# A routed stage moved into the program block of the stages ahead of it, one batch at a time

**Profile.** One profiled execution on the slowest core, in us unless ns is written; L12 is line 12 of the kernel. 1 busy time (PEld: TensorE's weight loads), 2 busy tenths in 40 slices (PEclk: granted clock), 3 DMA queues, 4 the chain that ended last, 5 costly groups with the idle time before them and its releaser, 6 DMA issues. The chain is left out here.

```text
span 959.3 us, 10351 instructions
## 1 busy us (share of the span) xinstructions
PE 859.4 (90%) x3540; PEld 586.2 (61%) x3540; DVE 708.3 (74%) x1035; ACT 615.4 (64%) x803; POOL 37.4 (4%) x46
## 2 busy tenths in 40 slices
PE   5889999979999999998998999999899966858782
PEld 4557787747777766776676777765444423647540
DVE  4787868797879889886889958898979863655135
ACT  4887866797688888677588666775667542112223
POOL 0000000000000000000000000012001120000021
PEclk9989999989999999999999999999999996986695
DMA  5200100020001011000003000000000003000002
GB/s 210 89 0 1 44 1 0 1 88 0 1 1 44 1 51 38 0 1 18 0 1 132 1 22 1 23 1 0 1 2 1 1 1 132 1 0 1 0 1 87
DMA packets 10362, 23.94 MB, mean 25 GB/s; under 512 B 1182, under 2 KB 2120, under 8 KB 9544
## 3 DMA queue, kind: packets, MB, share of 16 engines
q1 hardware_dynamic: 8936, 20.88, 6.4%
q10 hardware_dynamic: 1376, 2.41, 0.7%
HBM read 21.19 MB, written 2.10 MB: 24 GB/s over the span
## 5 line engine op out<-in xcount | busy, mean ns | idle before, releaser
L872 PE MATMUL bank<-x1l,W1h 128*128 128x512 f32 x256 | 111.9, 437 | 1.6 <-DVE x1l L710 1.5
L872 PE MATMUL bank<-hl,W2h 128*128 128x512 f32 x256 | 111.8, 437 | 0.0
L505 ACT ACTIVATE HF<-bank,allvec 128x512 f32<-128x512 f32 x128 | 82.6, 686 | 41.7 <-PE bank L874 31.0
L873 PE MATMUL bank<-x1h,W1l 128*128 128x512 f32 x256 | 101.6, 397 | 0.0
L874 PE MATMUL bank<-x1h,W1h 128*128 128x512 f32 x256 | 101.5, 397 | 0.0
L873 PE MATMUL bank<-hh,W2l 128*128 128x512 f32 x256 | 101.2, 395 | 0.0
L874 PE MATMUL bank<-hh,W2h 128*128 128x512 f32 x256 | 101.1, 395 | 0.0
L872 PE MATMUL bank<-xl,WAh 128*128 128x512 f32 x192 | 85.9, 447 | 16.9 <-DVE WAl L609 11.0
L585 ACT ACT_TABLE_LOAD x76 | 97.5, 1283 | 1.3
L722 DVE TENSOR_TENSOR hl<-HF,hh 128x1024 fp32r<-128x1024 f32 x64 | 79.4, 1241 | 2.2
L873 PE MATMUL bank<-xh,WAl 128*128 128x512 f32 x192 | 77.1, 402 | 0.0
(11 more groups left out here) (236 smaller groups left out, 1661.5 us busy)
## 6 DMA issues: line engine op xcount, KB each, us to landing
stgB<-w SPq DMA_DIRECT2D x8, 512.0 KB, 5.0
stgB<-w SPq DMA_DIRECT2D x4, 1024.0 KB, 4.8
stgA<-w_qkvo SPq DMA_DIRECT2D x12, 256.0 KB, 4.3
XF<-x_t ACTq DMA_DIRECT2D x4, 512.0 KB, 10.0
c_B<-x_t SPq DMA_DIRECT2D x4, 512.0 KB, 3.9
out_t<-f_R SPq DMA_DIRECT2D x4, 512.0 KB, 2.8
f_W<-f_w SPq DMA_DIRECT2D x1, 1364.0 KB
c_W<-cw SPq DMA_DIRECT2D x1, 1024.0 KB, 4.8
```

The source lines that it names most:

```text
L505: act.activation(HF[:, j % 2, f % 2], slot(f"U{f}", L, t), ACT.Gelu_apprx_tanh, bias=col(L, "b1", f)).then_inc(S["h"], 1)
L872: pe.matmul(out, wh, l, start=start, stop=False)
L873: pe.matmul(out, wl, h, start=False, stop=False)
```

**Old kernel.**

| | before |
|---|---|
| time, median of 3 | 965.6 us (962.2 to 966.05) |
| the profiled execution's own time | 961.01 us |
| its span | 959.3 us |
| TensorE (PE) busy | 859.4 us, 90% |
| VectorE (DVE) busy | 708.3 us, 74% |
| ScalarE (ACT) busy | 615.4 us, 64% |
| GpSimd (POOL) busy | 37.4 us, 4% |
| mean granted TensorE clock | 0.947 |

**Reference program.**

```python
x = _layernorm(x + _L0_attn_ref(x, ...))          # 4 layers: linear attention + FFN of 1024, gelu
x = _layernorm(x + _L0_xattn_ref(x, ctx, ...))    # cross attention to 77 keys, 16 heads of 16
x = _layernorm(x + _L0_ffn_ref(x, ...))           # the routed block:

scores = x @ w_router                             # one score for each token
_, idx = jax.lax.top_k(scores, CAP)               # the best 128 of 1024 tokens, in each batch
x_sel = jnp.take_along_axis(x, idx[:, :, None], axis=1)
h = rmsnorm(x_sel, g1)
q, k, v = (h @ W_qkv.T) ...                       # 16 heads of 16
att = softmax(where(mask, -inf, q k^T / 4)); o = att v
x_attn = o @ W_out.T
h2 = rmsnorm(x_sel + x_attn, g2)
x_ff = silu(h2 @ W1.T) * (h2 @ W2.T) @ W3.T       # 682 wide
out = x.at[idx].set(x_sel + x_attn + x_ff)
```

**Modification.** The routed stage has no block any more: its steps, named "f.", stand in the same step lists as those of the layers and the cross attention, and take banks from the same list of eight. Each batch goes through the routed part by itself (128 columns rather than 256), behind its own two cross tiles. The buffers of the routed part lie over buffers of the earlier stages that are finished, so each first use waits for the last use of what lay there. The orders of the layers and the cross attention are new lists as well, with the same steps. Semaphores of several events are joined into one counter, and the block that cleared semaphores is gone. The causal mask is added by TensorE (products with the identity into the score banks), the scores take two halves of 64 partitions, and the softmax sums come from a product of their own. The loads of the routed weights wait for the last products of the fourth layer.

```diff
 PE_ORDER                                   # its end, of the new list
+    c.den:11 c.pv:11 c.s:21 c.fifth:20 c.t:20 f.sc:00 f.tx:00 f.tx:01 c.t:21 c.s:22 c.s:23 c.o:10 c.s:24 c.t:22
...
+    c.var1:10 c.t:27 c.s:31 c.s:32 c.s:33 c.den:21 c.pv:21 f.tx:02 f.tx:03 f.sc:01 c.s:34 c.fifth:30 c.t:30
+    f.col:00 c.t:31 c.t:32 c.t:33 c.s:35 c.s:36 c.s:37 c.den:30 c.fifth:31 c.t:34 c.pv:30 c.t:35 c.t:36 c.t:37
+    f.rank:00 c.o:20 c.den:31 c.pv:31 c.o:21 f.rank:01 f.rank:02 f.rank:03 f.rank:04 f.rank:05 c.mean1:20
+    f.rank:06 f.rank:07 c.o:30 f.oh:00 c.o:31 c.var1:20 f.ga:00 c.mean1:30 f.ms:00 f.tx:10 f.tx:11 f.sc:10
+    f.qk:00 c.var1:30 f.v:00 f.mask:00 f.s:00 f.mask:01 f.sc:11 f.tx:12 f.tx:13 f.s:01 f.tp:00 f.col:10 f.pv:00
+    f.tp:01 f.rank:10 f.pv:01 f.rank:11 f.rank:12 f.ao:00 f.rank:13 f.rank:14 f.ms:01 f.rank:15 f.rank:16
+    f.f1:00 f.f2:00 f.f1:01 f.f2:01 f.rank:17 f.dn:00 f.oh:10 f.sct:00 f.sct:01 f.sct:02 f.ga:10 f.sct:03
+    f.mean:00 f.ms:10 f.mean:01 f.qk:10 f.var:00 f.v:10 f.mask:10 f.var:01 f.s:10 f.mask:11 f.s:11 f.tp:10
+    f.pv:10 f.tp:11 f.pv:11 f.ao:10 f.ms:11 f.f1:10 f.f2:10 f.f1:11 f.f2:11 f.dn:10 f.sct:10 f.sct:11 f.sct:12
+    f.sct:13 f.mean:02 f.mean:03 f.var:02 f.var:03
 DVE_ORDER                                  # its end
+    c.r1:10 c.r1:11 ... c.sub:33 c.sub:34
+    f.cmp:00 c.sub:35 c.sub:36 c.sub:37 c.cx:30 f.cmp:01 f.cmp:02 f.cmp:03 c.r1:20 f.cmp:04 f.cmp:05 c.cx:31
+    c.r1:21 f.cmp:06 f.cmp:07 c.xc1:20 f.oht:00 c.r1:30 c.r1:31 c.norm1:20 c.xc1:30 f.h:00 f.kv:00 c.norm1:30
+    f.max:00 f.max:01 f.pt:00 f.cmp:10 f.o:00 f.pt:01 f.cmp:11 f.cmp:12 f.o:01 f.cmp:13 f.cmp:14 f.x1:00
+    f.cmp:15 f.cmp:16 f.h:01 f.cmp:17 f.g:00 f.g:01 f.oht:10 f.add:00 ...
...
+    ahead.append(over(work[b], 0, f"f_ahead{b}", [P, ST, SEQ], BF16))       # over HF, xh
+    xN.append(over(tokens[b], 0, f"f_xN{b}", [P, ST, D]))                   # over hl, Ek
+    OHT.append(over("Q", 8192 + b * 4096, f"f_OHT{b}", [P, SEQ]))
...
     @block.sync
+        after(sp, "u_mm", LAST)
+        sp.dma_start(Wqkv[:, :, :].rearrange("p k n -> p (k n)"), f_qkv).then_inc(s_fw, 16)
+        after(sp, "d_mm", LAST)
+        sp.dma_start(fvec[:, :, :].rearrange("p v c -> p (v c)"), fvecs).then_inc(s_fw, 16)
...
     @block.tensor, routed_step
+            if step == "rank":
+                fafter(pe, "cmp", b, min(1 + 3 * (n + 1), 3 * ST))
+                ps = two("f.rank", b, 0)
...
+            if step == "mask":
+                for g in range(2):
+                    for h in range(HB):
+                        pe.matmul(two("f.mask", b, n)[:, g, h * P:(h + 1) * P], ident[:, :], causal[:, :], start=(h == 0),
+                                  stop=False)
+            if step == "s":
+                for g in range(2):
+                    r = slice(g * HALF, (g + 1) * HALF)
+                    mm = pe.matmul(two("f.mask", b, n)[:, g], sm["q"][r, n],
+                                   KBf[b][r, n].rearrange("p h k -> p (h k)"), start=False, stop=True)
...
 def program
-            trunk_stage(nc, trunk_sem, stage, XF, ...)
-        semaphores_reset(nc, own)
-        routed_stage(nc, sem, XF, ...)
+        program_stage(nc, sem, ctx, XF, ...)
```

More of the change, by code:

```diff
@@ L159 @@
 LAST = LAYERS * TILES - 1
+CAP = SEQ // 8
+assert CAP == P
+ST = SEQ // P
+DFF = D * 4 * 2 // 3
+DC = -(-DFF // P)
+NEG = -1e30
 LAYER_BANK_STEPS = (*(w + c for w in "KVQO" for c in "01"), *(f"U{f}" for f in range(FC)), "mean1", "mean2", "var1",
@@ L164 @@
                                             "den", "pv", "o"))
-TWO_BANKS = ("D0", "c.s")
-JOBS = [x for x in PE_ORDER if x[0] in LAYER_BANK_STEPS + CROSS_BANK_STEPS]
+ROUTED_BANK_STEPS = tuple("f." + s for s in ("sc", "tx", "col", "rank", "oh", "ga", "ms", "qk", "v", "mask", "tp", "pv", "ao",
+                                             "f1", "f2", "dn", "sct", "mean", "var"))
+TWO_BANKS = ("D0", "c.s", "f.rank", "f.oh", "f.mask", "f.tp")
+JOBS = [x for x in PE_ORDER if x[0] in LAYER_BANK_STEPS + CROSS_BANK_STEPS + ROUTED_BANK_STEPS
+        and (x[0] != "f.rank" or x[2] == 0)]
 assert len(JOBS) == len(BANKS)
@@ L258, in trunk_stage, with series @@
-    for k in "12":
-        for kind in ("r", "rs", "mean_mm", "xc", "sq", "ss", "var_mm", "newton", "rstd", "y"):
-            per_unit[kind + k] = 1
-        per_unit["guess" + k] = 3
-    S = {n: sem("l_" + n) for n in per_unit}
+    def series(first, shift, parts):
+        out = []
+        for name, shape, dt in parts:
+            out.append(over(first, shift, name, shape, dt))
+            shift += bytes_of(shape, dt)
+        return out
+    Wqkv = over("W1h", 10240, "f_Wqkv", [P, KC, 3 * D])
@@ new lines, in program_stage @@
+    ahead, Pf, PTf, final, xN, Rf, fsm, fmore, Srow, sg, OH, KBf, OHT = ([] for _ in range(13))
+    for b in range(BATCH):
+        ahead.append(over(work[b], 0, f"f_ahead{b}", [P, ST, SEQ], BF16))
+        Pf.append(over(work[b], 0, f"f_P{b}", [P, 2, HC, P]))
+        PTf.append(over(work[b], 8192, f"f_PT{b}", [P, 2, HC, P]))
+        final.append(series(work[b], 0, ((f"f_RS{b}", [P, TW], F32), (f"f_SQ{b}", [P, KC, TW], F32),
+                                         (f"f_SS{b}", [P, TW], F32), (f"f_Z0{b}", [P, TW], F32),
+                                         (f"f_Z2{b}", [P, TW], F32))))
+        xN.append(over(tokens[b], 0, f"f_xN{b}", [P, ST, D]))
+        Rf.append(over(tokens[b], 0, f"f_R{b}", [P, BT, KC, TW]))
+        fsm.append(dict(zip(("xs", "sq", "y0", "y2", "h", "q", "VE", "VO", "oT"), series(small[b], 0, [
+            (f"f_{n}{b}", [P, P] if n in ("y0", "y2") else [P, KC, P], F32)
+            for n in ("xs", "sq", "y0", "y2", "h", "q", "VE", "VO", "oT")]))))
+        fmore.append(dict(zip(("x1", "dN", "tie", "scol", "mx", "rec"), series(more[b], 0, (
+            (f"f_x1{b}", [P, KC, P], F32), (f"f_dN{b}", [P, D], F32), (f"f_tie{b}", [P, ST, P], BF16),
+            (f"f_scol{b}", [P, ST], F32), (f"f_mx{b}", [P, KC, HC], F32), (f"f_rec{b}", [P, KC, P], F32))))))
+        Srow.append(over(row[b][0], row[b][1], f"f_Srow{b}", [P, SEQ]))
+        sg.append(over(row[b][0], row[b][1], f"f_sg{b}", [P, DC, P]))
+        OH.append(over("Q", b * 4096, f"f_OH{b}", [P, ST, P]))
+        KBf.append(over("Q", b * 4096, f"f_KB{b}", [P, KC, HB, P]))
+        OHT.append(over("Q", 8192 + b * 4096, f"f_OHT{b}", [P, SEQ]))
@@ new lines, in program_stage, with declare @@
+    for k in "12":
+        events.update({"r" + k: (("r" + k, 1), ("rs" + k, 1)), "mean_mm" + k: (1,), "xc" + k: (1,), "sq" + k: (1,),
+                       "ss" + k: (1,), "var_mm" + k: (1,), "guess" + k: (3,),
+                       "y" + k: (("newton" + k, 1), ("rstd" + k, 1), ("y" + k, 1), (("x1", "xnew")[int(k) - 1], 2))})
+    def declare(prefix, events):
+        sems, at = {}, {}
+        for group, parts in events.items():
+            parts = [(group, p) if isinstance(p, int) else p for p in parts]
+            handle = sem(prefix + group)
+            total, base = sum(n for _, n in parts), 0
+            for name, n in parts:
+                sems[name], at[name] = handle, (total, base, n)
+                base += n
+        return sems, at
@@ L263, in trunk_stage @@
+    S, AT = declare("l_", events)
     WPARTS = ("k", "v", "q", "1a", "1b", "2")
@@ new lines, in program_stage, with fafter, fslot @@
+    FS, FAT = declare("f_", routed_events)
+    s_fw, s_fk, s_out = sem("f_w"), sem("f_k"), sem("f_st")
+    FK = 9
+    def fafter(eng, name, b, n=None):
+        total, base, e = FAT[name]
+        if b >= 0:
+            eng.wait_ge(FS[name], total * b + base + (e if n is None else n))
+    def fslot(step, b, n):
+        return bank[:, BANK_OF["f." + step, b, n]]
+    ROUTED_RELEASE = {"sc": ("srow", 1), "tx": ("xn", 1), "col": ("cmp", 1), "rank": ("oht", 1), "oh": ("oh", 1),
+                      "ga": ("sq", 1), "ms": ("h", 1), "qk": ("kb", 2), "v": ("vm", 2), "mask": ("max", 2),
+                      "tp": ("ptv", 1), "pv": ("o", 2), "ao": ("x1", 1), "f1": ("sil", 1), "f2": ("g", 1), "dn": ("dn", 1),
+                      "sct": ("r", 1), "mean": ("xc", 1), "var": ("out", 1)}
@@ L299, in tile_slice, with routed_released @@
+    def routed_released(eng, step, b, n):
+        name, k = ROUTED_RELEASE[step]
+        each = {"ms": 4, "mask": 2, "pv": 2, "var": 3}.get(step, 1)
+        if step in ("mean", "var"):
+            b, n = n // BT, n % BT
+        fafter(eng, name, b, each * n + k)
+        if step == "tp":
+            fafter(eng, "pta", b, n + 1)
     def tile_slice(t):
@@ L580, in cross_step, with routed_step @@
                 act.activation(dy[:, ch % 2], dy[:, ch % 2], ACT.Exp, scale=-1.0).then_inc(CS["dinv"], 1)
+        def routed_step(step, b, n):
+            sm, mo = fsm[b], fmore[b]
+            if step == "srow":
+                cafter(act, ("norm0", "norm1")[b], TILES - 1)
+                fafter(act, "sc_mm", b, n + 1)
```

(254 more changed lines are left out.)

898 lines of the change are left out of this document (296 added, 602 removed).

**After the run.** Faster: a run takes 7.5% less time than it did.

The changed kernel takes 892.0 us (median of 4 runs, 890.9 to 892.7); the kernel before took 963.9 us beside it. The ratio is 0.9255, with a 95% interval of 0.9224 to 0.9285. The profiled execution has a span of 889.4 us, 69.9 us less than the 959.3 us of before; the mean granted clock of TensorE rose from 0.947 to 0.983.

A forecast was written before the change was run, and what follows sets the result against it. The prediction took one dependent routed chain, with no engine as limit, to bound the last 160 us. It summed 790 + 54 + 50 + 22 = 916 us of span, some 4 us more as time: 920 us, range 892 to 948.

The forecast's parts named there:

- What bounds the end: Last 160 us: no engine is the limit; the routed stage is one dependent chain, starting once the last cross tile is normalised.
- 33 us of ranking leave the path: Routed stage: batch 0's scoring and ranking fall into the 30 us tail of the cross attention, so 33 us leave the path.
- The middle runs twice, 54 and 50 us in place of 89: Routed stage, gather to feed-forward product: run once per batch, 54 us and then 50 us in place of 89 us.
- Batch 0's part would be slowed, as it shares VectorE with batch 1's comparisons: Middle of batch 0: it shares VectorE with batch 1's comparisons, an added cost within the 54 us; no separate size given.
- A tail of 22 in place of 38 us: Final tiles of the routed stage: the tail holds two tiles rather than four, about 22 us in place of 38.
- The new order of the layers counted as nothing: Layers, where TensorE is nearly full already: the new order of steps gives nothing, give or take 10 us.
- batch 0's ranking to end at 790 us: End of the cross attention: batch 0's ranking ends at about 790 us, counted from the last unit's maximum at 767.5 us.
- 5 us for the scores and transposes put ahead of the maximum on TensorE: Cross attention, before batch 0's ranking: scores and transposes put ahead on TensorE add some 5 us.
- 17 us for the comparisons: Batch 0's ranking, after the last unit's maximum: comparisons mixed with the remaining cross steps take some 17 us.
- TensorE has little to do in the tail: End of the cross attention before the change, last unit's maximum to last write of XF: 30 us with little TensorE work.

**Why the prediction was nearly right, and what it missed.**

The kernel went from 963.9 to 892.0 us. I predicted 920 us, with a range of 892 to 948 us: the way was right, and the measured time lies on the lower end of the range, with single runs on both sides of it (890.9 to 892.7 us). That it still lies inside is luck: the new lists alone moved the point from which I counted by 20 us, twice what I had allowed for them.

The main cause is overlap. With the same routed steps put behind the cross attention, and batch 1 behind batch 0, the kernel takes 965.0 us and nothing is gained; letting batch 1's ranking and batch 0's final tiles run under the other batch takes it to 929.7 us, and letting batch 0's ranking run in the tail of the cross attention takes it to 892.0 us. The new lists of the layers and the cross attention add about 14 us of gain, and the routed chain itself became about 20 us longer, not shorter.

- **What bounds the end.** The prediction read the last 160 us as one dependent chain that begins when the last cross tile is normalised. This held: when only the lists of the layers and the cross attention were changed, the cross attention ended 13.9 us earlier, and the routed stage behind it kept its length, 161.3 us against 161.6.
- **33 us of ranking leave the path.** Right. Put back behind the cross attention, batch 0's ranking alone costs 18.9 us, and its one-hot matrix comes 34 us later; the rest of the loss is the lead of 19 us by which it now ends before the cross attention does, less 4 us by which the cross attention ends sooner without it. With batch 1's ranking and batch 0's final tiles put back between the two middles, they cost 39.6 us there.
- **The middle runs twice, 54 and 50 us in place of 89.** Measured: 50.2 and 49.2 us, 10 us more than 89 in all where I had counted 15. One batch's chain with nothing beside it takes 51.2 and 47.1 us, at granted clocks of 0.80 and 0.89; the 89 us were at 0.75. So going one by one is a cost by itself, as I had said. How much of it is the halved columns is open: the new chain also has the mask and the softmax sums on TensorE, and no run took these apart.
- **Batch 0's part would be slowed, as it shares VectorE with batch 1's comparisons.** On balance it was not: with batch 1's steps taken out from beside it, batch 0's middle took 53.5 us, and not less than the 50.2 us that it takes with them. The prediction had no term for TensorE's clock, which was 0.81 without these steps and 1.00 with them; what the sharing costs without this help no run shows.
- **A tail of 22 in place of 38 us.** Measured: 24.8 us.
- **The new order of the layers counted as nothing, and batch 0's ranking to end at 790 us.** This is the step that failed. It ended at 765.2 us, 25 us earlier, and 20 of these were there before the routed part comes in: the maximum of the last cross unit, from which I counted, moved from 767.5 to 747.2 us, and with the new lists alone in the old kernel it starts at 747.7 us. 13 of the 20 us come from the layers, which end that much earlier, since TensorE works 631 of the first 650 us instead of 614. I called TensorE nearly full there; 35 us of idle time stood in these 650 us, and 17 of them could be had. The other 7 come from the new order inside the cross attention, which puts the last maximum further from its end: the tail behind it grew from 30 to 36 us with the lists alone, and to 37 us in the changed kernel.
- **5 us for the scores and transposes put ahead of the maximum on TensorE, 17 us for the comparisons.** The first did not show: the maximum starts at 747.2 us with these steps ahead of it, at 747.7 us with the same lists in the old kernel, and at 745.4 us in the changed kernel with the routed steps behind the cross attention. So they cost 2 us at most, and this is the rest of the 25. The second was right: 18 us from the maximum to the one-hot matrix. That TensorE has little to do in the tail was only partly so: it worked for 18.0 of the 30.2 us before, and for 36.8 of the 37.4 us now.

The span was forecast at 916 us and is 889.4 us. Of the 27 us between, the end of batch 0's ranking makes 25 and the middles 5, less 3 for the longer tail. So the error was nearly all in one term, and most of that is what the new lists give.

**What to carry to other kernels.**

This short stage of dependent steps at the end of a program gained from work to share the engines with, not from a shorter chain: splitting it into two pieces made the kernel's span 17 us longer when the pieces ran one by one, and still gained 56 us over the better lists alone once each piece could lie under something else. To forecast such a change, find the last moment at which its first piece is still held up, and count from there by pieces. And when a diff rewrites the order of a stage that looks full, count the idle time of its fullest engine first: 35 us in 650 is 95% busy, and still held 14 us, more than a per cent of the whole.

**What the hardware showed.**

The work put in between costs the chain little on balance, because the granted clock of TensorE goes up with it. The same 24 products of the feed-forward part (two records of the trace each) took 6.0 us in batch 0 of the changed kernel, where batch 1's ranking keeps TensorE at work and the granted clock is 1.00, and 8.9 us in the kernel without overlap, where TensorE had waited 2.5 us just before them and the clock is 0.66 over the stretch. The timeline of TensorE, of the changed kernel:

```profile
805.14 6.02 PE L1500 MATMUL bank<-f_h,f_W 128*128 128x128 f32 x48 [0.98 <-DVE f_h L1098]
```

and of the kernel without overlap:

```profile
838.33 8.86 PE L1519 MATMUL bank<-f_h,f_W 128*128 128x128 f32 x48 [2.53 <-DVE f_h L1117]
```

The 0.66 is a mean of two levels. In windows of 1 us the granted clock is 0.50 in the first five, 0.52 in the sixth, and 1.00 in the rest; two of them (window, length, busy time of PE, PEld, DVE, ACT and POOL, granted clock, DMA share, GB/s):

```profile
842.30:843.30 1.00, 1.00 (x6) 1.00 (x6) 0.00 (x0) 0.41 (x1) 0.00 (x0) 0.50 0.00 0
...
844.30:845.30 1.00, 1.00 (x10) 0.92 (x9) 0.22 (x1) 0.00 (x0) 0.00 (x0) 1.00 0.00 0
```

The Trainium skill gives in "TensorE: Matmul & The Clock Gate" (Part 1, on the clock gate) two states of this clock, 1.2 and 2.4 GHz, set by how busy TensorE has been recently. The trace agrees: these windows show half and full speed, with one switch between.

What the clock is worth by itself shows in batch 1's middle, which ran with nothing beside it in two kernels: the one with only batch 1 put behind batch 0, and the one without any overlap. It has the same 260 records on TensorE in both, and VectorE and ScalarE are busy for the same time (14.6 and 10.1 us). At a mean clock of 0.80 it took 50.8 us, with TensorE busy for 37.7 us; at 0.89 it took 47.1 us, with TensorE busy for 33.9 us. Its gather, in the first kernel at a clock of 0.55 and in the second at 1.00:

```profile
862.52 6.67 PE L1452 MATMUL bank<-f_OH,f_xN 128*128 128x128 f32 x32 [1.16 <-issue]
...
893.00 3.81 PE L1452 MATMUL bank<-f_OH,f_xN 128*128 128x128 f32 x32 [1.16 <-issue]
```

So 3.8 us of TensorE time were 3.7 us of the chain. From this comes an estimate for batch 0: alone, its 260 records kept TensorE busy for 37.9 us at a clock of 0.80, which makes 30.3 us at 1.00. Its 51.2 us would then be some 44 us at the full clock, so that in the 50.2 us of the changed kernel the work in between costs some 6 to 7 us and the clock gives about as much back. No run held the clock at 1.00 without this work, so the split stays an estimate.

The changed kernel also switches ScalarE's function table more often, 86 times against 79 behind the first load: 6 of these come with the new lists of the layers and the cross attention (85 with the lists alone), and one is in the routed part, which has four switches instead of three, whether its batches overlap or not. One stands in the tail. The timeline of ScalarE there, of the changed kernel:

```profile
874.34 1.06 ACT L792 ACTIVATE f_SQ<-f_R 128x1024 f32<-128x1024 f32 x1 [1.54 <-DVE f_R L1155]
875.42 1.28 ACT L808 ACT_TABLE_LOAD   x1
...
876.71 0.69 ACT L799 ACTIVATE f_Z<-bank,consts 128x512 f32<-128x512 f32 x1
```

This switch costs the 1.28 us of the load, with 0.01 us behind it. The Trainium skill gives in "ScalarE: Activation LUTs" (What ACT_TABLE_LOAD costs) the same 1283 ns for the load, and about 1.38 us more for a drain at every switch; here the trace shows no such drain, neither ahead of the load nor behind it, and the measurement decides.

Left open: in the changed kernel with all routed steps behind it, the cross attention ends at 780.4 us, and 3.4 us later with the same lists in the old kernel. 0.8 us of this stand at the end of the layers already, and 2.4 us at the maximum of the last cross unit; in the old kernel the granted clock of TensorE is 0.58 from 741.0 to 744.6 us, just ahead of it, and in the other it is 1.00 there. Whether joined semaphores, the layout, the banks or only the clock of this one execution give these 3 us was not tried.
